# A fused early-fusion network on eight cores: a new last stage, with the expert gates broadcast by DMA

## What was changed

- The gates of the last block are no longer spread by TensorE. SyncE writes the transposed gates of a pair to DRAM (8 rows an image) and loads them back with a source that is broadcast over 128 partitions, four experts at a time (128 x 4 x 384 float32, 786 KB), into one of two buffers `wb`. The splitting of these gates into three bf16 parts goes with it.
- The PSUM banks `t` and `w` are given up; `l` has three slots, each with a semaphore of its own, and also takes the gates of the first two blocks. The lag from first to second layer is three tiles, `gl` has four buffers and `gw` three.
- The shared MLP is the first of an image's tiles instead of the last.
- The order of the steps is new. Routing of the first pair (`r1_top:0`, `r1_wt:0`) now stands behind `f_out:1` and among the first tiles of image 0, and all work of the second pair between later tiles.
- The second block's GpSimd additions are folded into one VectorE operation for a pair, and its constant factor into its output weights.
- Semaphores that were raised at the start of the stage to stand for work already done are now counted with an offset instead.
- `x_out` works on one image at a time, and its 96 KB are stored right behind it.

```diff
-NE, LAG = E1 + 1, 2
-GELU = tuple(f"x{e}" for e in range(NE))
-STEPS = """
...
-    r1_logits:0 f_l3:3 r1_top:0 f_out:1 g_ln:1 r1_wt:0 x0:0 x1:0 g_norm:1 g_gate:1 x2:0 g_out:1
...
-"""
+NE, LAG = E1 + 1, 3
+EXPERT = (E1, *range(E1))
+FIRST_LAYER = tuple(f"x{j}" for j in range(NE))
+SECOND_LAYER = tuple(f"y{j}" for j in range(NE))
+CHAINS = """
+    f_l1:0 r0_wt:0 r0_ln:1 f_l1:1 f_l2:0 f_pick:0 f_l2:1 f_pick:1 r0_norm:1 f_l3:0 r0_logits:1 f_l3:1 f_out:0
+    f_l1:2 g_ln:0 f_l1:3 f_l2:2 r0_top:1 g_norm:0 f_l2:3 g_gate:0 r0_wt:1 f_pick:2 g_out:0 r1_ln:0 f_l3:2 f_pick:3 f_l3:3
+    r1_norm:0 r1_logits:0 f_out:1
 """
+BESIDE = {0: "r1_top:0", 2: "r1_wt:0 g_ln:1", 4: "g_norm:1", 5: "g_gate:1", 7: "g_out:1", 8: "r1_ln:1", 11: "r1_norm:1 r1_logits:1", 12: "r1_top:1",
+          14: "r1_wt:1", 14 + LAG - 2: "x_out:0", 23 + LAG - 2: "x_out:1", 32 + LAG - 2: "x_out:2"}
+def token_order():
+    order = CHAINS.split()
+    tiles = [(j, i) for i in range(B) for j in range(NE)]
+    for t in range(len(tiles) + LAG):
+        if t < len(tiles):
+            order.append("x%d:%d" % tiles[t])
+        if t >= LAG:
+            order.append("y%d:%d" % tiles[t - LAG])
+        order += BESIDE.get(t, "").split()
+    order.append("x_out:%d" % (B - 1))
...
+            @block.sync
+            def _(sp):
+                for p in range(PAIRS):
+                    used(sp, L_AT["r1_wt", p, 0])
+                    sp.dma_start(gates[PER * p:PER * p + PER].rearrange("i e l -> e i l"), wTf["r1"][0:E1, PER * p:PER * p + PER, :]).then_inc(s["w_dram"], 16)
+                    for i in range(PER * p, PER * p + PER):
+                        if i == PER * p:
+                            sp.wait_ge(s["w_dram"], 16 * p + 16)
+                        if i >= 2:
+                            sp.wait_ge(s["gw"], E1 * (i - 1))
+                        for part in range(2):
+                            at = slice(4 * part, 4 * part + 4)
+                            sp.dma_start(wb[i % 2][:, at, :], gates[i:i + 1, at, :].broadcast_to([128, 4, L])).then_inc(s[f"wb{i % 2}_{part}"], 16)
+                for i in range(B):
+                    sp.wait_ge(s["o_used"], O_AT["x_out", i, 0] + 1)
+                    sp.dma_start(out[i].rearrange("(j p) c -> p j c", p=128), image(i)).then_inc(stored, 16)
+                sp.wait_ge(stored, 16 * B)
...
-                        if e < E1:
-                            wait_for(pe, s["w_used"], W_AT[step, n, 0])
-                            pe.matmul(w_ps[:, 0:L], pick1[:, 128 * e:128 * e + 128], wTb["r1"][:, n], start=True, stop=True)\
-                                .then_inc(s["w_ps"], 1)
...
-                        v.wait_ge(s["w_ps"], W_AT[step, n, 0] + 1)
...
-                        v.tensor_tensor(gw[e % 2][:, :, :], gl[(NE * n + e) % 3][:, :, :],
-                                        w_ps[:, 0:L].unsqueeze(1).broadcast_to([128, 2, L]), ALU.mult).then_inc(s["w_used"], 1)
+                        v.wait_ge(s[f"wb{n % 2}_{(j - 1) // 4}"], 16 * (n // 2) + 16)
+                        if tile >= 3:
+                            m, f = divmod(tile - 3, E1)
+                            v.wait_ge(s["x_l2"], NE * m + f + 2)
+                        v.tensor_tensor(gw[tile % 3][:, :, :], gl[(NE * n + j) % 4][:, :, :],
+                                        wb[n % 2][:, j - 1].unsqueeze(1).broadcast_to([128, 2, L]), ALU.mult).then_inc(s["gw"], 1)
```

More of the change, by code:

```diff
@@ L1347, in top_two @@
     done("rzs")
+    if not again:
+        v.tensor_tensor(at["wp"][:, :, 0:e], at["es"], each(at["rzs"]), ALU.mult).then_inc(sig("wp"), 1)
+        return
     v.tensor_tensor(at["w"], at["es"], each(at["rzs"]), ALU.mult).then_inc(sig("w"), 1)
@@ L1386, in wait_for, with token_stage @@
         eng.wait_ge(signal, count)
-def token_stage(nc, mem):
+def token_stage(nc, mem, out, stored):
     h_all, W, Wr = mem["h"], mem["W"], mem["Wr"]
[L1392 to L1398, removed]
+    ORDER = token_order()
+    SLOTS = 3
+    L_AT = bank_users(ORDER, {"r0_norm": 1, "r0_wt": 1, "g_norm": 1, "r1_norm": 1, "r1_wt": 1, "g_gate": 1,
+                             "f_l1": 3, "f_l2": 3, "f_pick": 1, "f_l3": 1, **{x: 1 for x in FIRST_LAYER}})
+    O_AT = bank_users(ORDER, {"r0_logits": 1, "r1_logits": 1, "f_out": 1, "g_out": 1, "x_out": 1})
     ROUTE = {"r0": (E0, "gw", "tie0", "bias0", True), "r1": (E1, "wr", "tie1", "bias1", False)}
     NORMS = ("r0", "g", "r1")
+    BEFORE = {"r0": 1, "g": 0, "r1": 0}
     with ExitStack() as ctx:
@@ L1405, in token_stage @@
         r0 = mem["r0"]
-        nb = {"r0": r0["norm"], **{stage: norm_buffers(sb, stage) for stage in ("g", "r1")}}
+        nb = {"r0": r0["norm"], "g": norm_buffers(sb, "g"), "r1": norm_buffers(sb, "r1", False)}
+        for k in ("hc", "hs"):
+            nb["r1"][k] = nb["g"][k]
         gb = {"r0": r0["gate"], "r1": gate_buffers(sb, "r1", E1)}
@@ L1410, in token_stage @@
         wTf = {stage: sb(stage + "wTf", [32, B, L]) for stage in ROUTE}
[L1411 removed]
+        wTb = sb("wTb", [32, B, L], BF16)
         half = sb("half", [128, PT])
[L1413 removed]
+        pick0 = sb("pick0", [32, 2 * 128], BF16)
         h1 = [sb(f"h1{k}", [128, 5, L]) for k in range(2)]
         h2 = [sb(f"h2{k}", [128, 3, L]) for k in range(2)]
[L1416 removed]
@@ L1417, in token_stage @@
[L1417 to L1425, removed]
+        ftotal = [sb(f"ftotal{k}", [128, L]) for k in range(2)]
@@ new lines, in token_stage @@
+        gscale, glo = sb("gscale", [128, 1]), sb("glo", [128, C])
+        th = sb("th", [64, PER, L])
+        gl = [sb(f"gl{k}", [128, 2, L]) for k in range(4)]
+        gw = [sb(f"gw{k}", [128, 2, L]) for k in range(3)]
+        wb = [sb(f"wb{k}", [128, E1, L]) for k in range(2)]
+        xtotal = [sb(f"xtotal{k}", [128, L]) for k in range(2)]
+        gates = nc.dram_tensor("k_gates", (B, E1, L), F32, kind="Internal").ap()
+        l_ps = [ps(f"l{k}", [128, 2, 512]) for k in range(SLOTS)]
+        a_ps, o_ps = ps("a", [128, 512]), ps("o", [128, 512])
@@ L1426, in token_stage @@
         out_ps = o_ps[:, 0:PT * C].rearrange("p (a b) -> p a b", b=C)
-        logits_ps = t_ps[:, 0:PT * E1].rearrange("p (a b) -> p a b", b=E1)
-        s = signals(nc, ctx, "k_", "consts picked half zeros rows t_ps t_used l_ps l_used w_ps w_used x_l2 a_used o_ps h th sg" + " " + " ".join(
+        logits_ps = o_ps[:, 0:PT * E1].rearrange("p (a b) -> p a b", b=E1)
+        s = signals(nc, ctx, "k_", "picked half zeros rows gscale glo wp_zeros wp_ones l_ps o_ps o_used th y gw x_l2 a_used w_dram" + " " + " ".join(
+                [f"l_used{k}" for k in range(SLOTS)] + [f"wb{k}_{i}" for k in range(2) for i in range(2)] +
@@ L1440, in _ @@
                 pl.memset(half[:, :], -0.5).then_inc(s["half"], 1)
[L1442 to L1447, removed]
-                pl.wait_ge(s["half"], 1)
+                pl.wait_ge(s["half"], 1)
+                pl.memset(y[64:128], 0.0).then_inc(s["zeros"], 1)
+                pl.wait_ge(s["zeros"], 1)
@@ L1450, in _ @@
+                pl.memset(y[64:65], 1.0).then_inc(s["rows"], 1)
+                pl.wait_ge(s["rows"], 1)
+                pl.tensor_scalar(gscale[0:64, :], W("gnb", rows=64), 0.5, None, ALU.mult).then_inc(s["gscale"], 1)
+                pl.wait_ge(s["gscale"], 1)
+                pl.tensor_scalar(glo[:, :], W("glo"), gscale[:, :], None, ALU.mult).then_inc(s["glo"], 1)
+                pl.wait_ge(s["glo"], 1)
                 for step, n in ORDER:
@@ L1452, in _ @@
                     if part == "ln":
-                        pl.wait_ge(s[stage + "_ve"], n + 1)
+                        count = n + 1 - BEFORE[stage]
+                        pl.wait_ge(s[stage + "_ve"], count)
                         pl.tensor_tensor(nb[stage]["rs"][:, n], nb[stage]["ve"][:, n], half[:, :], ALU.pow).then_inc(s[stage + "_rs"], 1)
[L1455 to L1462, removed]
@@ L1464, in _ @@
             @block.tensor
             def _(pe):
-                def second_layer(n, e):
-                    if e < E1:
[L1468 to L1486, removed]
+                def to_tokens(step, n, totals, weights, images):
+                    wait_for(pe, s["o_used"], O_AT[step, n, 0])
+                    for k, i in enumerate(images):
+                        for j in range(NT):
+                            at = 128 * j
+                            pe.matmul(out_ps[:, NT * k + j, :], totals[i % 2][:, at:at + 128], W("both"), start=True, stop=False)
+                            mm = pe.matmul(out_ps[:, NT * k + j, :], wTf[weights][:, i, at:at + 128], W(ROUTE[weights][3], rows=32),
+                                           start=False, stop=True)
@@ L1521, in _ @@
                     if step == "f_l1":
+                        if n == PER:
+                            used(pe, L_AT["r0_norm", 1, 0])
                         for q in range(3):
                             at = L_AT[step, n, q]
-                            wait_for(pe, s["l_used"], at - 1)
```

(126 more changed lines are left out.)

203 lines of the change are left out of this document (89 added, 114 removed).

## The program it belongs to

```python
h = tok(x)                                   # 64x64 image -> 256 tokens of 64 channels
h = concatenate([h, txt], axis=1)            # 384 tokens an image
h = h + attention(_layernorm(h))
h = h + L0_ffn(_layernorm(h))                # shared MLP + best 2 of 4 experts, 3 layers each
h = h + L1_attn(_layernorm(h))               # group norm of groups of one: bias * silu(x @ wg) @ wo + bias
h = h + L1_ffn(_layernorm(h))

def L1_ffn(x):
    shared = gelu(x @ W1s + b1s) @ W2s + b2s
    rw = softmax(x @ Wr)
    topw, topi = top_k(rw, 2)
    topw = topw / sum(topw)
    mask = sum(one_hot(topi, 8) * topw[..., None], axis=-2)
    hid = gelu(einsum('bsd,edf->bsef', x, W1p) + b1p)       # 8 experts, 64 -> 256
    priv = einsum('bsef,efd->bsed', hid, W2p) + b2p         # 256 -> 64
    return shared + einsum('bsed,bse->bsd', priv, mask)
```

## Where the time went without the edit

| what | value |
|---|---|
| median of 3 runs | 568.46 us (567.54 to 569.87) |
| the profiled execution: time, span of its slowest core | 567.03 us, 565.3 us |
| spans of the 8 cores | 558.1 to 565.3 us |
| busy: TensorE, VectorE, ScalarE, GpSimd | 447.3, 334.3, 275.6, 133.1 us |
| TensorE's granted clock, mean over this core's span | 0.870 |
| gate-spreading matmuls `k_w<-k_r1wTb,k_pick` (L1585) | x32, 371 ns each |
| GpSimd `k_sg`, in the second block | x4, 817 ns each |
| last sum copied to SBUF (`k_xtotal`) | from 554.12 us on |
| last `x_out` matmuls, last addition to `h` | from 554.65, from 559.86 us |
| DMA `n_scratch<-n_parts` (288 KB), a SBUF to DRAM copy | 3.5 us to landing |
| DMA `w<-pack_dram` (545 KB), DRAM to SBUF | 6.5 us to landing |
| DMA of the output (384 KB) | 3.2 us to landing |

### Its profile

One profiled execution on the slowest core, in us unless ns is written; L12 is line 12 of the kernel. 1 busy time (PEld: TensorE's weight loads), 2 busy tenths in 40 slices (PEclk: granted clock), 3 DMA queues, 4 the chain that ended last, 5 costly groups with the idle time before them and its releaser, 6 DMA issues. The chain is left out here.

```text
span 565.3 us, 8466 instructions; the slowest of 8 cores (558.1 to 565.3 us)
## 1 busy us (share of the span) xinstructions
PE 447.3 (79%) x3064; PEld 250.4 (44%) x3064; DVE 334.3 (59%) x670; ACT 275.6 (49%) x708; POOL 133.1 (24%) x103
## 2 busy tenths in 40 slices
PE   1478989761899889989997987378978878689885
PEld 1134434320566556656575765224534433224223
DVE  1434774741787999889888997721545432642341
ACT  1313323320799889968987874044422314342430
POOL 0093070310130137415720282230010010000000
PEclk9978999995699999999999999559667556899997
DMA  8940000196059019602910000000000000000001
GB/s 231 332 141 0 1 2 0 33 151 67 1 120 133 2 44 141 72 1 80 158 17 2 1 3 1 0 2 0 2 0 0 1 0 0 1 1 1 0 0 29
DMA packets 22297, 25.04 MB, mean 44 GB/s; under 512 B 3184, under 2 KB 21616, under 8 KB 21744
## 3 DMA queue, kind: packets, MB, share of 16 engines
q1 hardware_dynamic: 22256, 24.50, 22.3%
HBM read 19.38 MB, written 5.11 MB: 43 GB/s over the span
## 5 line engine op out<-in xcount | busy, mean ns | idle before, releaser
L971 ACT ACTIVATE a_e<-a_s,a_nmx 128x384 f32<-128x384 f32 x192 | 111.5, 595 | 15.3 <-DVE a_nmx L1053 14.9
L1053 DVE TENSOR_REDUCE a_nmx<-a_s 128x2 f32<-128x768 f32 x96 | 91.2, 951 | 10.7 <-PE a_s L840 10.2
L850 PE MATMUL a_t<-w,a_e 128*128 128x128 f32 x576 | 86.5, 282 | 8.5 <-DVE a_dt L1081 7.0
L850 PEld LDWEIGHTS a_t<-w,a_e 128*128 128x128 f32 x576 | 68.1, 144 | 29.4 <-DVE a_dt L1081 11.6
L1719 DVE TENSOR_TENSOR k_gw<-k_gl,k_w 128x768 f32<-128x768 f32 x32 | 30.5, 954 | 48.7 <-PE k_a L1475 38.4
L1664 ACT ACTIVATE k_gl<-k_l 128x768 f32<-128x768 f32 x36 | 29.1, 811 | 50.5 <-PE k_l L1581 50.5
L1081 DVE COPY a_dt<-a_t 128x384 f32<-128x384 f32 x96 | 51.8, 540 | 0.5 <-PE a_t L850 0.3
L979 ACT COPY a_dt<-a_t 128x384 f32<-128x384 f32 x96 | 47.6, 496 | 7.4 <-PE a_t L850 7.3
L840 PE MATMUL a_s<-n_ke,n_qe 96*128 96x384 bf16 x96 | 25.5, 351 | 21.3 <-SPq L764 16.4
L971 ACT ACTIVATION_READ_ACCUMULATOR a_e<-a_s,a_nmx 128x1 f32 x192 | 41.7, 217 | 0.0
L1581 PE MATMUL k_l<-k_hTr,w 64*128 64x384 f32 x144 | 39.6, 610 | 1.6 <-ACT k_r1wTf L1619 1.6
(11 more groups left out here) (367 smaller groups left out, 784.8 us busy)
## 6 DMA issues: line engine op xcount, KB each, us to landing
n_scratch<-n_parts SPq DMA_DIRECT2D x16, 288.0 KB, 3.5
w<-pack_dram SPq DMA_DIRECT2D x1, 3920.0 KB, 32.2
n_qe<-n_scratch SPq DMA_DIRECT2D x12, 192.0 KB, 7.1
n_ke<-n_scratch SPq DMA_DIRECT2D x12, 192.0 KB, 9.2
a_qe<-n_scratch SPq DMA_DIRECT2D x12, 192.0 KB, 6.0
a_ke<-n_scratch SPq DMA_DIRECT2D x12, 192.0 KB, 7.6
x_r<-x_dram SPq DMA_DIRECT2D x1, 2048.0 KB, 12.3
t_x<-x_dram SPq DMA_DIRECT2D x1, 2048.0 KB, 22.1
```

Source lines behind the costliest of these rows:

```text
L850: mm = pe.transpose(t_ps[m][:, 128 * j:128 * j + 128], E[u % 3][:, m, 128 * j:128 * j + 128], W("ident"))
L971: a = act.activation(E[u % 3][:, m, :], s_ps[u % 2][:, m, 0:L], ACT.Exp, bias=nmx[:, u % 4, m:m + 1], accum_out=Z[k][:, u, m:m + 1])
L1053: v.tensor_reduce(nmx[:, u % 4, :], s_ps[u % 2][:, :, 0:L], AX_X, ALU.max, negate=True).then_inc(s["mx"], 1)
```

## Expected

TensorE's own work, 1.67 us a tile, was to replace a 2.28 us two-engine loop. First product near 462, work to 529, tail to 537.5 (28 us less); clock costs 7, merged steps give 3: -24, so 544 us, range 531 to 557.

## Measured

New time over old: 0.9463, so faster.

| | before | changed |
|---|---|---|
| median, runs of the same chip | 569.16 us (567.54 to 570.6, 4 runs) | 538.31 us (536.44 to 541.14, 4 runs) |
| ratio | | 0.9463, 95% interval 0.9412 to 0.9514 |
| profiled execution: time, slowest core's span | 567.03, 565.3 us | 537.91, 536.1 us |

The kernel became 30.9 us faster. The forecast was 544 us, with 531 to 557 as the range.

A forecast was written before the change was run, and what follows sets the result against it.

The forecast's parts named there:

- What bounds the tiles: Near the end: a loop through VectorE and the single gate bank, 2.28 us a tile, becomes TensorE's own work, 1.67 us.
- The start of the first pair's routing: First pair's routing, now behind `f_out:1`: taken to start at 441 us, where its transposes stood before.
- This term of 3 us: Ahead of the first pair's routing: merged steps and dropped semaphore counts give about 3 us.
- The wait for the first broadcast: Ahead of the first gated tile: routing 9 us, transposes and copy 2, write 3, broadcast 6; first product ends near 462.
- The work behind it: TensorE behind the first product: 55 us of first and second layers, about 12 for second pair's steps and three `x_out`: 529.
- way to the other side: Broadcast wait leaves TensorE at 1.2 GHz for images 0 and 1, second pair's chain late: about 575 us; slower, chance 0.04.
- The clock: TensorE's clock, at 0.50 before, stays there another 15 us because of the new wait, taking back 7 us.
- The tail: End of the kernel: 11.2 us becomes about 8.5 with half the `x_out` matmuls, ending at 537.5.

## Review

### Why the forecast was right in direction and range, and where its steps missed

**The main cause.** The change made the kernel 30.9 us faster, and the new source of the gates is the largest part of it. With the broadcast DMA put alone into the kernel before (no gate matmuls, no splitting of the gates into bf16 parts), the time fell by 22 us (549.1 against 571.2, ratio 0.962). Before, each gated tile had a gate matmul in TensorE's order, through one PSUM bank that VectorE had to free. This cost twice: 11.9 us of matmuls (32 of 0.37), and 18 waits of together 11.6 us, in which TensorE stood still because VectorE was at a product, a norm or a routing. With the DMA the work is gone, and one such wait of 3.1 us was left; the stretch of the tiles fell from 95.2 to 75.5 us. In the new order too the source of the gates counted: with two PSUM slots and the gate matmuls put back, the kernel took 0.985 of the kernel before's time (561.1 us against 571.2), with two slots and the broadcast 0.957 (544.0 against 568.5). That is 16 us; between cores of nearly the same granted clock the stretch of the tiles differed by 13.4 us, 11.8 of them TensorE's work.

**What bounds the tiles.** The prediction said: a loop of product, gate matmul and second layer, 2.28 us a tile, becomes 1.67 us of TensorE's own work. That is what came: 0.84 + 0.80 us, tile after tile, and TensorE busy for 15.0 of 15 us. The greater depth was not needed for it: with the broadcast alone, at two slots, a lag of two and two product buffers, a tile took 1.64 us as well. The prediction had the loop close at the single gate bank, and there it was wrong: a third product buffer alone, with the single bank kept, opened it, to 1.9 us a tile. Nor was this loop the main thing to be rid of. With it open the kernel stayed at 569.2 us against 568.5: the steady rows stood for some 12 of 36 tiles, and most of the waiting was in single waits of up to 3.0 us behind VectorE's chains.

**The start of the first pair's routing.** The prediction let this routing, which now stands behind the first block's output for the second pair (`f_out:1`), begin at 441 us, with 3 us gained ahead of it as a separate term. On the slowest cores, counted from the start of the stage, `f_out:1` ended some 13 us earlier (61.0 against 73.9): 3.6 us of the stage's start, where TensorE waited for memsets on VectorE before its first matmul; 5.5 us in the chains up to the logits of the first pair's gates, where TensorE was busy for 44.8 us at a mean granted clock of 0.84 instead of 51.0 at 0.75; the rest because the last third layer no longer stood behind the logits. The third slot is needed for the chains' part: with two slots they took 57.3 us on the median core instead of 53.2, and the whole kernel 544.0. Why the clock was higher there stays open. This term of 3 us is the one that was most under-sized.

**The wait for the first broadcast.** Forecast: 9 us of routing, 2 for transposes and copy, 3 for the write, 6 for the broadcast, 20 in all. Measured: 4.7 (430.70 to 435.38), 1.7, 1.67 and 5.70, with the handovers 13.8 us. The broadcast was sized right, the write at nearly twice what it took; the routing was read from its distance to the next step, an upper bound that held idle time. The kernel before already had VectorE through it in 5.8 us. So the first gated second layer came at 445.6 us and not at 462: some 10 us of that by the earlier start, 6 by the shorter chain. The Trainium skill, page "DMA: Bandwidth & Descriptors", section "Anatomy of one DMA", gives a fixed 2.0 us or so and bytes over 436 GB/s, fitted on another issuing path; the estimate by it is 3.8 us for 786 KB. The trace has 5.70 us, and the measurement decides.

**The work behind it.** Forecast: 55 us of tiles, 12 us for the second pair's steps and three `x_out`, 7 for the clock, 74 in all. Measured: 84.1 us on the slowest core, 80.3 on the median one. This step failed in the other direction and took back part of what the earlier ones gave. The work itself was sized well: on the slowest core TensorE was busy for 75.4 us. The other 8.6 us are waits, which the sum put at nothing, though the prediction named a late second pair as part of its way to the other side. VectorE stood still for 9.2 us ahead of the first product and could start the second pair's chain only when the broadcast had landed: TensorE then waited 4.3 us for the second block's norm, 1.3 for the last block's, 0.9 for a copy on ScalarE and 2.1 for the gates.

**The clock.** Forecast: another 15 us at half clock, worth 7. From 445.6 to 464.6 us TensorE was granted 0.51 and was busy for 14.7 us, half of which is 7.3; from there to the last second layer it was granted 0.97. So this term was right in the sum of the work behind the first product. It was no loss against the kernel before, which also had 0.50 from 445 to 475 us: over the stretch of the tiles the mean granted clock was 0.87 before and 0.90 after, on the median cores.

**The tail.** Forecast 8.5 us instead of 11.2; measured 6.5. Half the small matmuls, at full clock (0.36 us a pair, where the last ones of the kernel before took 0.62), half the addition and a store of 96 KB. No run separated these.

**The way to the other side** (half clock for two whole images, a late second chain, 575 us) did not come: half clock lasted for 19 us, and the second chain was late by single waits of up to 4.3 us.

**Why the sum still came close.** The forecast of 24 us less was too small by 7. Counted from its terms, the start was 10 us better than forecast, the wait for the first broadcast 6 and the tail 2, and the waits behind it were 9 to 10 us worse. That misses of both signs left the time inside the range is in part luck.

**What stays open.** Of the stage's 30 us on the median core, the broadcast alone gives 18.7 in the old order and 13.1 in the new one; the head gives 3.6, the tail 4.7, the third slot 7. By the ratios of the times, all of the change but the broadcast and the third slot gives 1.5% (0.985), the broadcast 2.8% more and the third slot about 1%. What the new order gives by itself wasn't isolated. With the broadcast in both, the stretch from the logits to the last second layer took 101.7 us in the old order and 102.4 in the new one. Where the first pair's routing was put ahead of `f_out:1` again, the stage became 5.9 us shorter on the median core of the profiled execution, but the timed intervals overlap (0.934 to 0.945 against 0.941 to 0.951), so a gain is not shown.

### What to carry to other kernels

Price an instruction on the bounding engine by its work and by every wait that its place in the order causes: here 11.9 us of small matmuls brought 11.6 us of waits with them, because each stood in TensorE's order behind work of VectorE, an engine that had other things to do. A steady loop read from the end of a chain says little on the sum until its tiles are counted. If data goes through a DMA to get off the bounding engine, look at when it is first needed: the first use pays the full latency, here 9.3 us, and an engine that waits in order for it (VectorE, 9.2 us) holds up all that stands behind it. Starting it earlier brought the first use 4.7 us forward in the traces; a shorter time is not shown.

### What the runs showed of the hardware

- A DMA whose source is broadcast over 128 partitions ran beside saturated matmuls without any cost that the trace shows: at 217 GB/s into the core TensorE was busy for 15.00 of 15 us, at 0.84 and 0.80 us a group as elsewhere. The first one of 786 KB took 5.70 us; the eight of that core took 4.5 to 10.3.
- Even a kernel with little idle time on TensorE runs part of its time at 1.2 GHz, and not the same part on every core. With gate matmuls in the new order, the same stretch of the same program took 94.6 us at a granted 0.89 on three cores and 107.0 us at 0.78 on two, and the slowest core is the time. The Trainium skill, page "TensorE: Matmul & The Clock Gate", Part 1, says that "the default state is throttled, and activity releases the throttle"; the trace agrees in that a group of four second-layer matmuls took 0.87 us right before the wait of 6.86 us and 1.55 us right after it. It doesn't show that activity alone brings the clock back: in the kernel before, TensorE was busy for 13.41 of the 15 us from 460 to 475, at 0.50 throughout.
